# The adjacency of an attention stage turned into additive masks by GpSimd

## The edit

ScalarE keeps the masks of the first two batches. Those of batches 2 to 15 are computed by GpSimd, with `tensor_scalar` (times 2^53, minus 2^53) in place of an activation. In GpSimd's order the mask of batch 2i+2 stands between the first and the second adding transfers of pair i+2, that of batch 2i+3 behind the second ones and ahead of the two powers. GpSimd waits once, at its first body, until ScalarE's two masks are counted.

```diff
+            def mask(i, j):
+                b = 2 * i + j
+                wait_alone(pool, (C["sum"], b - 1), (C[f"adj{j}"], 16 * i + 16))
+                nc.gpsimd.tensor_scalar(adjF[j][:, :].bitcast(BF16), adjI[j][:, :], -NEG, NEG, ALU.mult, ALU.add).then_inc(C["conv"], 1)
+
             def body_c(i, o):
+                if isinstance(i, int) and i == 0:
+                    pool.wait_ge(C["conv"], 2)
                 if has(i + 2):
                     combine(i + 2, 0)
+                if has(i + 1):
+                    mask(i + 1, 0)
+                if has(i + 2):
                     combine(i + 2, 1)
+                if has(i + 1):
+                    mask(i + 1, 1)
                 if has(i - 1):
                     route_power(i - 1)
                 if has(i - 2):
...
                     if q == 2 and has(p):
                         elu_exp(2 * p + 1, 1)
-                    if q == 3 and has(i + 1):
-                        mask(C, 2 * i + 2, 0, i + 1)
                     if q == 4 and has(i + 1):
                         graph_x(C, i + 1, 1)
-                        mask(C, 2 * i + 3, 1, i + 1)
                     if q == 5 and has(i + 1):
                         wh_part(2 * i + 2, 0)
```

## The program it belongs to

```python
def _L1_gnn_ref(h, adj, W, a):
    NEG_BIG = -9000000000000000.0
    Wh = jnp.einsum('bnf,of->bno', h, W)
    s1, s2 = Wh @ a1, Wh @ a2
    e = leaky_relu(s1[:, :, None] + s2[:, None, :], 0.2)
    e = jnp.where(adj == 0, NEG_BIG, e)
    attention = jax.nn.softmax(e, axis=-1)
    return jax.nn.elu(jnp.einsum('bij,bjf->bif', attention, Wh))

x = x + _L0_gnn_ref(_layernorm(x), adj, ...)
x = x + _L0_ffn_ref(_layernorm(x), ...)     # top 2 of 8 experts
x = x + _L1_gnn_ref(_layernorm(x), adj, ...)   # this stage
x = x + _L1_ffn_ref(_layernorm(x), ...)     # top 2 of 8 experts
```

## Where the time went without the edit

| | before |
|---|---|
| median of 3 runs | 1074.81 us (1071.42 to 1075.9) |
| profiled execution, its own time | 1081.29 us |
| span of its trace | 1079.7 us |
| PE busy | 791.8 us (73%) |
| DVE busy | 770.4 us (71%) |
| ACT busy | 580.9 us (54%) |
| POOL busy | 551.7 us (51%) |
| mean granted TensorE clock | 0.853 |

### Profiler output for the unedited kernel

How to read it: one execution, slowest core, us unless ns; L and a number is a source line. 1 busy time by engine, 2 the same in 40 slices (tenths; PEclk the granted TensorE clock), 3 DMA queues, 4 the chain that set the end, 5 groups by cost and what they waited for, 6 DMA issues and landing times.

```text
span 1079.7 us, 25156 instructions
## 1 busy us (share of the span) xinstructions
PE 791.8 (73%) x6976; PEld 609.4 (56%) x6976; DVE 770.4 (71%) x2765; ACT 580.9 (54%) x1067; POOL 551.7 (51%) x526
## 2 busy tenths in 40 slices
PE   2366766737899999995065576676763499999996
PEld 2355655636566666663055566665662266776774
DVE  6788888773588888884057778888666167777775
ACT  3344555310566666652279988889861144444452
POOL 0006766767177777777312254344343436665565
PEclk9777787755999999998589977979885689999998
DMA  9814433114744444440934444442111556545542
GB/s 283 290 41 147 148 127 125 53 50 151 149 91 97 86 95 91 90 89 8 233 71 99 104 140 129 111 121 96 42 42 42 172 157 173 138 103 102 105 98 46
DMA packets 158657, 122.43 MB, mean 113 GB/s; under 512 B 105344, under 2 KB 121614, under 8 KB 158536
## 3 DMA queue, kind: packets, MB, share of 16 engines
q1 hardware_dynamic: 134920, 74.87, 26.9%
q0 software_dynamic: 21024, 41.07, 14.4%
q10 hardware_dynamic: 2592, 5.01, 1.3%
HBM read 61.23 MB, written 47.04 MB: 100 GB/s over the span
## 4 chain that ended last, share of the span: by engine, by line
PE 44%; DVE 19%; issue 14%; ACT 7%; POOL 6%; DMA 4%; SPq 3%; DVEq 1%; ACTq 0%; POOLq 0%
PE ps L939 6%; PE ps L935 5%; PE ps L954 5%; PE ps L953 5%; PE ps L936 5%; PE ps L955 5%; POOL slots L522 4%; PE ps L981 3%; PE ps L841 3%; DVE xr L1200 2%; DMA xs<-ys 2%; ACT xn L601 2%; DVE stage L1449 1%; PE ps L1054 1%; DVE ix L1234 1%
## 5 line engine op out<-in xcount | busy, mean ns | idle before, releaser
L692 ACT ACTIVATE eb<-ps,cw 128x256 f32<-128x256 f32 (+1 forms) x392 | 205.8, 557 | 190.9 <-PE ps L939 167.8
L1411 DVE TENSOR_TENSOR adjF<-eb,adjI 128x512 f16<-128x512 f32 x274 | 190.1, 694 | 43.5 <-ACT adjI L696 35.4
L1410 DVE CAST adjI<-eb 128x512 f16<-128x512 f32 x235 | 106.7, 454 | 75.3 <-ACT eb L692 73.8
L522 POOL DMA_INDIRECT slots<-rows,posi x64 | 66.6, 1041 | 106.8 <-DVE posi L1275 88.6
L953 PE MATMUL ps<-wx,adjI 128*128 x624 | 112.5, 219 | 0.0
L954 PE MATMUL ps<-wx,adjI 128*128 x624 | 112.4, 219 | 0.0
L955 PE MATMUL ps<-wx,adjF 128*128 x624 | 112.4, 219 | 0.0
L557 POOL DMA_INDIRECT ys<-eb,idg x80 | 84.5, 1056 | 49.3 <-issue 28.3
L1044 PE MATMUL ps<-cw,stage 128*128 128x128 f32 x256 | 46.7, 310 | 78.5 <-DVE stage L1471 78.4
L557 POOL DMA_INDIRECT ys<-upd,idg x76 | 81.7, 1075 | 26.0 <-issue 26.0
L557 POOL DMA_INDIRECT out_dram<-eb,adjI x60 | 61.2, 1021 | 64.5 <-issue 40.6
(11 more groups left out here) (216 smaller groups left out, 2349.3 us busy)
## 6 DMA issues: line engine op xcount, KB each, us to landing
adjI<-in_adj_dram SPq DMA_DIRECT2D x32, 1024.0 KB, 5.5
xs<-ys POOLq DMA_DIRECT2D x32, 256.0 KB, 4.3
adjI<-slots SPq DMA_DIRECT2D x59, 130.0 KB
slots<-padr ACTq DMA_DIRECT2D x18, 272.0 KB, 2.8
stage<-in_L_ffn_W_dram SPq DMA_DIRECT2D x3, 1024.0 KB, 9.3
slots<-padr SPq DMA_DIRECT2D x9, 288.0 KB, 2.5
slots<-padr POOLq DMA_DIRECT2D x6, 272.0 KB, 4.6
rows<-slots SPq DMA_TRANSPOSE x98
```

Source lines behind the costliest of these rows:

```text
L522: nc.gpsimd.indirect_dma_start(slots[l], bass.IndirectOffsetOnAxis(ap=posi[w][:, c:c + 1], axis=0), held(l, w)[:, c * ROWS[l]:(c + 1) * RO ...
L692: last = nc.scalar.activation(place(l, hbuf(q), c), place(l, bank(q), c), ACT.Gelu, bias=bias, scale=1.0 / WS)
L1410: ch(nc.vector.tensor_copy(hi, hbuf(q)))
L1411: nc.vector.tensor_tensor(lo, hbuf(q), hi, ALU.subtract).then_inc(S["lo"], 1)
```

## Forecast, written ahead of the run

ScalarE was taken as nearest to setting the pace in the attention stage, VectorE close behind. Half of 4 us per pair, 2.0, times seven gave 14 to 15 us saved: 1060 us, range 1047 to 1076.

## Measured

New time over old: 1.0177, so slower.

The changed kernel takes 1094.29 us (median of 4, 1091.14 to 1094.71) against 1074.84 us (median of 4): ratio 1.0177, 95% interval 1.0153 to 1.0201, so 19 us (16 to 22) slower. The range of the prediction, 1047 to 1076 us, does not hold it, and the direction is wrong.

A forecast was written before the change was run, and what follows sets the result against it.

The forecast's parts named there:

- free room: GpSimd in the attention stage: masks estimated at up to 10 us per pair, on top of 16 of 34, fit.
- strongest rival: GpSimd mask takes 8 us or more, or VectorE's two-SBUF-operand maxima stand still: 2 us lost per pair, 1090 us; slower 0.13.
- a power that is late for the routing: Within the slower case: GpSimd's power before the routing comes late, VectorE stops in order behind it, 2 us lost per pair.
- the last sum of the odd batch: Second mask can start after this VectorE sum (687.4 us) and would end before the power at 693.36 us.
- 14 to 15 us: Gain from ScalarE's 28 us of freed masks: 2.0 us per pair, half of the 4, times seven, all on the path.
- The reason given: Why only half counts: ScalarE falls to about 24 us per pair, below VectorE's 26, and the exponentials loop keeps its latencies.
- the estimated 3 to 5: GpSimd's time in us for one mask, estimated because no row prices this form there.

## Afterwards

### Why the prediction was wrong

**The main cause.** GpSimd's masks over 2048 columns and VectorE's instructions with two SBUF operands did not run side by side. A mask, 1.89 us by itself, kept one such instruction of VectorE from finishing, nearly every time: 13 of the 14 masks, 26.0 us of VectorE's busy time in all, on a VectorE that already set the pace together with ScalarE. With the masks cut to 4 columns and everything else of the change in place, VectorE's busy time was back at 770.4 us and the kernel ran at 0.9929 of the time before, 7.6 us faster; with whole masks it ran at 1.0177. The difference is 26.7 us, close to the 26.0 us that VectorE was held.

The Trainium skill states this in SBUF — State Buffer, section "Who interferes with whom": VectorE's second pair of SBUF ports is GpSimd's only pair, it is locked for a whole instruction, and a VectorE instruction with two SBUF inputs, or a copy or cast in a mode with two ports, contends with a GpSimd instruction that reads SBUF, while one with at most one SBUF input outside those modes does not. The traces agree for the masks: the leaky maximum over 128x4, both inputs in SBUF, took 1.83 us for 0.16, and beside spare GpSimd instructions of the masks' form and size a pair of casts over 128x8, from SBUF to SBUF, took 1.68 us for 0.23, while under the same GpSimd instruction those with one input in PSUM kept 0.15 and 0.16 us. Whether the casts ran in a mode with two ports no trace shows. The traces do not agree for GpSimd's powers: these read two SBUF operands of 8 columns and are recorded at 1.64 to 2.04 us, and six VectorE instructions with two SBUF inputs ran inside them at their usual 0.16 and 0.69 us. So here the recorded length of a GpSimd instruction does not by itself say how long it holds VectorE.

**The step that failed.** The prediction treated GpSimd's idle time as free room: 18 of 34 us per pair. GpSimd did have the room, but a mask there takes VectorE's time as well. The sum held no term for it, and what it left out measured 26.0 us. The prediction did name the standstill as its strongest rival (maxima over two SBUF operands stand still while a mask runs, 1090 us) and gave slower 0.13. But it let the loss come through a power that is late for the routing, 2 us a pair. The power was not late; VectorE lost the time itself, in the maxima, additions and a subtraction that were held. The rows of before could have bounded it: VectorE was busy 25.3 to 27.2 us in stretches of 30 to 34, part of it with two SBUF operands, so a mask was likely to meet such an instruction and to add up to its own length.

**Where the second mask was put.** The prediction saw that it can start when VectorE has done the last sum of the odd batch, and took that as early enough. That puts the two side by side. The sum's count releases the mask and VectorE goes on to the leaky maximum 0.2 us later. The mask starts 0.07 us ahead of that instruction, and ScalarE's next exponentials need the bias behind it. With only this mask on GpSimd, seven in all, the kernel took 1085.08 us, ratio 1.0095, and all seven held that maximum, 1.83 to 1.86 us for 0.16.

**The gain from ScalarE was half of what was counted.** 14 to 15 us were counted for 28 us of freed work; the kernel with 4-column masks shows 7.6 us (4.3 to 10.9), with a granted clock of 0.89 against 0.86, whose part in it was not separated. The reason given, that VectorE and the loop of exponentials, maximum, transpose and copy stay, was right, and the size was not. ScalarE's busy time itself fell by 24.2 us (580.9 to 556.7), not by 28. Without the stretched instructions a pair took 32.6 to 33.6 us, with VectorE busy 27.3 to 27.6 and ScalarE only 25.4 to 26.4:

```profile
640.92:673.52 32.60, 20.35 (x136) 17.37 (x136) 27.32 (x135) 25.45 (x50) 17.06 (x17) 0.90 0.49 133
673.52:707.14 33.62, 23.66 (x166) 20.58 (x165) 27.59 (x137) 26.32 (x52) 16.80 (x16) 0.90 0.46 126
707.14:740.18 33.04, 23.91 (x176) 21.46 (x175) 27.51 (x134) 26.43 (x54) 15.62 (x15) 0.90 0.47 128
```

These are whole pairs of the kernel with 4-column masks (columns: stretch, us; busy us and instructions of PE, PEld, DVE, ACT, POOL; granted clock; DMA). Two whole pairs of the kernel before:

```profile
645.02:679.43 34.41, 24.15 (x153) 21.29 (x152) 27.25 (x133) 29.64 (x54) 16.12 (x14) 0.80 0.46 121
679.43:713.20 33.77, 23.53 (x169) 21.24 (x167) 27.44 (x136) 28.86 (x53) 16.04 (x14) 0.90 0.45 125
```

So ScalarE lost about 3 us per pair and the pair about 1: VectorE was nearly as full as ScalarE, and little but its waits for exponentials, 12.9 us in 600 to 760 us, could be won.

**What was right.** The masks fit GpSimd, at 1.9 us and not the estimated 3 to 5. Later second transfers and earlier adjacency loads did not make the kernel slower: with 4-column masks adding transfers landed in 5.9 us instead of 4.3 and adjacency loads in 7.1 instead of 5.5, and the kernel was faster. Whether they took a part of ScalarE's gain was not separated. The power ahead of the routing was not late: in the changed kernel as before it started 0.1 us behind its input from VectorE, after 4.3 to 5.5 us of idle time in the pairs in question.

**What stays open.** Of the 34 us that spare GpSimd work cost beside ScalarE's own masks, VectorE's busy time explains 29.3; the granted clock was lower there, 0.81 from 545 to 815 us against 0.86, and its part was not separated. The same holds for the changed kernel's 0.84, though with the masks in four pieces the kernel lost 10 us at 0.87. And in three collisions of the changed kernel VectorE's instruction is recorded as starting 0.6 to 0.7 us ahead of the mask and is still held, 3.0 to 3.1 us over its usual time, more than the mask's 2.6; beside the spare work two such were held 4.1 us. GpSimd was issuing its adding transfers just then. The transfers alone are not the cause: with 4-column masks the maximum of the exponentials (128x512, two SBUF operands) started while they were issued and kept its 0.69 us. Whether a mask behind them begins earlier than recorded stays open, and so does why the powers hold nothing.

### What to carry to other kernels

Before work is moved to GpSimd, list what VectorE executes beside it. Here a GpSimd instruction that streams 2048 columns from SBUF held the next VectorE instruction with two SBUF operands, even one of 4 columns, until about its own end, so its price on a busy VectorE was near its own duration (26 us for 14 masks of 1.9 us); powers over 8 columns, though about as long, cost nothing. A wait that releases the GpSimd work from a VectorE count puts the two side by side. Four pieces instead of one lessened the loss from 19 to 10 us, VectorE instructions with an operand in PSUM passed, and the one mask that met VectorE idle cost it nothing. And count a freed engine by what the next engine in the loop leaves: 24 us off ScalarE's busy time were worth about 7.6.

### What the runs showed of the hardware

- GpSimd turned 128x2048 int32 into bf16 with a multiply and an add in 1.89 us, faster than ScalarE's 1.99, while one kind of power over 128x8 took 1.75 us and the other 2.06 (means). Four pieces of 512 columns took 2.36 us in all.
- A held VectorE instruction waited for what was left of the mask, short or long: 4 columns started 0.07 us into a mask of 1.89 us and were held 1.67 us longer; 512 columns started 0.8 us into a mask recorded at 2.60 us and were held 1.7 us.
- GpSimd's powers over 8 columns (1.64 to 2.04 us) and the masks cut to 4 columns held no VectorE instruction, and neither did the issue of the adding transfers by itself.
- The five masks that follow two adding transfers without a gap and meet VectorE are recorded at 2.56 to 2.62 us, beginning before the issue of the transfers ends, while four columns at the same place are recorded at 0.87 to 0.92 us instead of 0.18; the other nine masks are at 1.89 to 1.91.
